# One tile of four gathered instead of copied in the last group of each lap of a message-passing layer

## The edit

`TILES` gives for each layer how many of the four tiles of the copied group are copied by columns: four in layers 0 to 2, as before, and three in layer 3. In layer 3 the copying engines take three columns of every quad of edges instead of four (15 and 9 at each position), and `held` has 384 columns. GpSimd gathers the fourth tile with one indirect DMA into the ninth slot of `gat`, after the gathers of the group before it; `gathered_value` counts it. For the copied group TensorE waits for `held` and for the gather, multiplies 256 and 128 columns of `held` by `Wm1a`, and transposes the gathered tile into the last 128 columns of `pre`.

```diff
--- before.py
+++ after.py
@@ -32,6 +32,8 @@
 QUADS = GE // QUAD
 ACT_QUADS = 80
 AHEAD = 3
+
+TILES = [J, J, J, 3]
 
 
 _BLOCKS = [("Wpre", D), ("Wm2", D), ("We", D), ("Wm1a", D), ("Wm1b", D), ("W1_0", D), ("W1_1", D),
@@ -356,7 +358,8 @@
         def gathered_value(g, l):
 
             if g.slot(SLOTS) == SLOTS - 1:
-                return lap_value(g, l, 16 * J)
+                before = 16 * LAPS * sum(2 * J - TILES[k] for k in range(l))
+                return g.uses(LAP).value(16 * (2 * J - TILES[l]), before + 16 * (2 * J - TILES[l] if copied(g, l) else J))
             return slot_value(g, l, 16 * J)
 
         def is_general(eng):
@@ -526,9 +529,9 @@
                                compare_op=ALU.not_equal, fill=1.0, base=0,
                                channel_multiplier=1).then_inc(pool_consts, 1)
 
-            def gather(table, to, indices, done):
-
-                for j in range(J):
+            def gather(table, to, indices, done, tiles=range(J)):
+
+                for j in tiles:
                     pool.indirect_dma_start(
                         out=gat[:, to, j * D:(j + 1) * D], out_offset=None, in_=table,
                         in_offset=bass.IndirectOffsetOnAxis(ap=idx[:, indices, j:j + 1], axis=0),
@@ -536,7 +539,7 @@
 
             def gather_group(l, table, g, early=False):
                 q = gat_slot(g, l)
-                if copied(g, l):
+                if copied(g, l) and TILES[l] == J:
                     return
                 if g.slot(SLOTS) == 0:
                     pool.wait_ge(idx_loaded[g.slot(LAP) // SLOTS], lap_value(g, l, 16))
@@ -545,7 +548,7 @@
                 elif not early:
                     pool.wait_ge(window_added, g.value(1, l * G + 1))
                 pool.nop(nofuse=True)
-                gather(table, q, g.slot(LAP), gathered[q])
+                gather(table, q, g.slot(LAP), gathered[g.slot(SLOTS)], range(TILES[l] if copied(g, l) else 0, J))
 
 
             for g in range(SLOTS):
@@ -682,19 +685,18 @@
                                 pe.wait_ge(hid_ready, g.value())
                             if copied(g, l):
                                 pe.wait_ge(rows_made, lap_value(g, l))
-                            else:
-                                pe.wait_ge(gathered[g.slot(SLOTS)], gathered_value(g, l))
+                            pe.wait_ge(gathered[g.slot(SLOTS)], gathered_value(g, l))
                             pe.wait_ge(hotT_ready, g.value(1, 1))
                             for h in range(2):
                                 half = slice(h * WIN, (h + 1) * WIN)
                                 pe.matmul(pre[0:D, h, 0:GE // 2], bwin[half, rs, :], hotT[half, b, :],
                                           start=True, stop=False)
-                            for h in range(2 if copied(g, l) else 0):
-                                mm = pe.matmul(pre[0:D, h, 0:GE // 2], wt("Wm1a"),
-                                               held[:, h * (GE // 2):(h + 1) * (GE // 2)], start=False, stop=True)
-                            for j in range(0 if copied(g, l) else J):
+                            if copied(g, l):
+                                pe.matmul(pre[0:D, 0, 0:2 * P], wt("Wm1a"), held[:, 0:2 * P], start=False, stop=True)
+                                pe.matmul(pre[0:D, 1, 0:P], wt("Wm1a"), held[:, 2 * P:3 * P], start=False, stop=False)
+                            for j in range(TILES[l] if copied(g, l) else 0, J):
                                 mm = pe.matmul(pre[0:D, j // 2, j % 2 * P:(j % 2 + 1) * P],
-                                               gat[:, g.slot(SLOTS), j * D:(j + 1) * D], ident[:, :],
+                                               gat[:, gat_slot(g, l), j * D:(j + 1) * D], ident[:, :],
                                                start=False, stop=(j % 2 == 1), is_transpose=True)
                             mm.then_inc(pre_ready, 1)
                         g = s.back(2)
@@ -850,7 +852,7 @@
                 following = node_numbers(mine[0])
                 for quad, after in zip(mine, mine[1:] + [None]):
                     nodes, following = following, node_numbers(after) if after else None
-                    for place, node in zip(quad, nodes):
+                    for place, node in list(zip(quad, nodes))[0:TILES[l]]:
                         ins = act.activation(cols[0:D, column(place):column(place) + 1],
                                              XT[l][:, bass.ds(node, 1)], ACT.Identity)
                 if position % SLOTS == SLOTS - 1:
@@ -862,7 +864,7 @@
                     act.wait_ge(act_copied, lap_value(g, l, 2, plus=2))
                     act.wait_ge(dve_copied, lap_value(g, l, 2, plus=2))
                     act.wait_ge(pre_ready, g.uses(LAP).value(LAP, SLOTS))
-                    act.activation(held, cols[0:D, :], ACT.Identity).then_inc(rows_made, 1)
+                    act.activation(held[:, 0:TILES[l] * P], cols[0:D, 0:TILES[l] * P], ACT.Identity).then_inc(rows_made, 1)
                     act.wait_ge(rows_made, lap_value(g, l))
                     act.sem_inc(cols_used, 1)
                     return
```

## What the kernel has to compute

```python
def _L3_gnn_ref(h, Wm1, bm1, Wm2, bm2, Wu1, bu1, Wu2, bu2, drop_mask, src, dst):
    n = h.shape[0]
    e = jnp.concatenate([h[src], h[dst]], axis=-1)
    e = jax.nn.relu(e @ Wm1 + bm1) @ Wm2 + bm2
    e = e * drop_mask                      # edge_attr_96 here
    m = jax.ops.segment_sum(e, dst, num_segments=n)
    z = jnp.concatenate([h, m], axis=-1)
    return jax.nn.relu(z @ Wu1 + bu1) @ Wu2 + bu2
...
x = _layernorm(x + _L3_gnn_ref(...), axis=-1)
```

## Baseline

| | us |
|---|---|
| time, median of 3 runs (lowest to highest) | 8237.96 (8235.3 to 8243.45) |
| profiled execution: its time, its span | 8245.59, 8243.8 |
| GpSimd busy | 6008.7 (73%) |
| TensorE busy (weight loads) | 5014.5 (61%) (4022.0, 49%) |
| ScalarE busy | 4855.7 (59%) |
| VectorE busy | 4543.0 (55%) |

### One profiled run, no edit

The page is one execution under the profiler, slowest core; times in us unless marked ns, Lnnn a source line. Parts: engine busy times, 40 slices in busy tenths (PEclk is TensorE's granted clock), DMA queues, the critical chain, the costliest instruction groups (busy, mean ns, idle before and its releaser), DMA issues. The chain is left out here.

```text
span 8243.8 us, 223867 instructions
## 1 busy us (share of the span) xinstructions
PE 5014.5 (61%) x26302; PEld 4022.0 (49%) x26302; DVE 4543.0 (55%) x26676; ACT 4855.7 (59%) x34797; POOL 6008.7 (73%) x6357
## 2 busy tenths in 40 slices
PE   6888888888443443443433443344358888888888
PEld 5777677767333333333333333333346566565565
DVE  5555555556555555655544444444466666666565
ACT  5666666665555555555555555555556666666665
POOL 6777777775677777777677777777757777777775
PEclk9999999999999999999999999999999999998998
DMA  3222222221333333333211111111124444444443
GB/s 85 55 56 55 55 55 56 55 55 46 84 83 85 84 82 85 85 82 85 68 41 42 41 41 41 42 41 41 42 77 122 119 119 119 116 121 117 117 117 99
DMA packets 540945, 621.30 MB, mean 75 GB/s; under 512 B 249848, under 2 KB 425721, under 8 KB 539257
## 3 DMA queue, kind: packets, MB, share of 16 engines
q0 software_dynamic: 199680, 307.11, 16.9%
q1 hardware_dynamic: 339665, 296.85, 12.4%
q10 hardware_dynamic: 112, 4.92, 0.3%
HBM read 583.67 MB, written 24.58 MB: 74 GB/s over the span
## 5 line engine op out<-in xcount | busy, mean ns | idle before, releaser
L854 ACT ACTIVATE cols<-nodes_b 96x1 f32 x16640 | 1994.6, 194 | 1015.6 <-issue 962.7
L854 ACT ACTIVATE cols<-nodes_a 96x1 f32 x16640 | 1991.3, 194 | 965.2 <-issue 959.2
L605 PE MATMUL ps<-hot,msg 128*96 128x64 f32 x9984 | 1616.3, 331 | 1105.7 <-DVE nodes_b L1039 531.3
L605 PEld LDWEIGHTS ps<-hot,msg 128*96 128x96 f32 x9984 | 1497.2, 240 | 1517.9 <-issue 845.7
L532 POOL DMA_INDIRECT gat<-tab_a,idx x1560 | 1478.2, 948 | 561.2 <-issue 448.7
L532 POOL DMA_INDIRECT gat<-tab_h,idx x1560 | 1518.6, 973 | 485.6 <-issue 474.2
L532 POOL DMA_INDIRECT gat<-in_x,idx x1560 | 1473.3, 944 | 499.6 <-issue 463.0
L532 POOL DMA_INDIRECT gat<-tab_x,idx x1560 | 1473.7, 945 | 498.6 <-issue 473.6
L1014 DVE COPY cols<-nodes_b 96x1 f32 x9984 | 1203.3, 150 | 1055.0 <-issue 1054.2
L1014 DVE COPY cols<-nodes_a 96x1 f32 x9984 | 1202.2, 150 | 774.5 <-issue 774.0
L605 PE MATMUL ps<-hot,gat 128*96 128x64 f32 x3328 | 633.1, 372 | 1104.9 <-DMA gat<-tab_x,idx 690.5
(11 more groups left out here) (128 smaller groups left out, 3866.0 us busy)
## 6 DMA issues: line engine op xcount, KB each, us to landing
attr<-in_attr SPq DMA_DIRECT2D x832, 192.0 KB
drow<-in_dst_rows SPq DMA_DIRECT2D x832, 64.0 KB
attr<-in_attr0T SPq DMA_DIRECT2D x416, 64.0 KB
gat<-in_x,idx POOLq DMA_INDIRECT x1560
gat<-tab_h,idx POOLq DMA_INDIRECT x1560
gat<-tab_x,idx POOLq DMA_INDIRECT x1560
gat<-tab_a,idx POOLq DMA_INDIRECT x1560
bwin<-tab_b SPq DMA_DIRECT2D x832, 24.0 KB
```

The lines of the kernel that those rows point to most:

```text
L605: mm = pe.matmul(ps[b][0:D, 0:WIN], lhs[:, j * D:(j + 1) * D], hot[:, g.slot(4), j * WIN:(j + 1) * WIN], start=(j == 0), stop=(j == J - 1))
L854: ins = act.activation(cols[0:D, column(place):column(place) + 1], XT[l][:, bass.ds(node, 1)], ACT.Identity)
```

## Expected

No single engine was taken to bound layer 3, but a chain of waits through VectorE's copies, SyncE's loads and ScalarE's last copies; 1.8, 0.6 and 0.15 us gave 2.5 us a lap, 66 us in 26 laps: 8172 us, range 8130 to 8222.

## Timing with the edit

The kernel needs nearly the same time, 0.23% less.

| | us |
|---|---|
| before, median of 17 runs (lowest to highest) | 8239.52 (8235.3 to 8250.39) |
| after, median of 17 runs (lowest to highest) | 8220.57 (8203.1 to 8234.64) |
| after / before | 0.9977 (95% interval 0.9969 to 0.9984) |
| profiled execution after: its time, its span | 8203.1, 8201.2 |

What follows compares the result with a forecast made beforehand.

Steps and rivals of the forecast that it cites:

- copies beside SyncE's stretch: Layer 3, copies running alongside SyncE's row and window loads: removing them saves nothing, since SyncE's loads stay the same.
- the first part: Start of a layer 3 lap: five VectorE positions on the path save 1.8 us, held about 0.15 us.
- ScalarE's last position: End of a layer 3 lap, before held is written: five fewer ScalarE copies save 0.6 us a lap.
- The copies' cost: Layer 3 column copies: each occupies ScalarE or VectorE for 0.12 us.
- 61 gathers: GpSimd in a layer 3 lap, one gather added: 75.4 us at 1.24 us each, below the new lap of 76.8 us.
- The strongest way to the other side: GpSimd still loses 4.7 us to full buffers and limits the lap at 80.1 us, about 8260 us; slower overall: chance 0.08.
- the cap: GpSimd's 75.4 us of gathers a layer 3 lap limits the gain to 3.9 us a lap, or 100 us.

## Afterwards

### Why the prediction was right in direction and too large

**The main cause.** The kernel got 19 us faster (8239.52 to 8220.57 us, ratio 0.9977, 0.9969 to 0.9984), where 66 us were forecast. Up to the loads of the thirteenth group of a lap the shorter copies won 2.1 us, about what was forecast for that part, and 1.2 us of it was lost behind them. The groups, made faster, ran up against loads that SyncE could not issue as much sooner. TensorE then stood idle for 2.3 us, where it had been 0.3 us, and did the next piece of work partly at the lower of its two clock levels, 1.2 GHz, in every one of 20 laps looked at. With one of the four row and window loads of a group left out, the same change was worth 40.9 us (8201.51 to 8160.61 us), and the clock fell there in 5 laps of 20.

The table shows where it was won and lost. A lap has 16 groups; `hid` is ScalarE's step of a group, with the first of which a lap begins; `held` is the buffer to which ScalarE copies the finished columns once a lap; the window load is the last load that a group needs from SyncE before VectorE can make its one-hot matrix `hotT`; the window sum is the one for which the update of the nodes in that lap waits. Numbers are us, means of laps 5 to 24 of the two traces (over all laps they were 79.1 and 78.3 us long); the load counts as issued at the end of its issue.

| stretch of a lap | before | after | difference | forecast |
|---|---|---|---|---|
| copy to `held` to window load of group 13 issued | 65.4 | 63.3 | −2.1 | −1.95 |
| from there to `hotT` of group 13 | 1.8 | 2.1 | +0.4 | 0 |
| from there to the window sum | 4.7 | 5.8 | +1.0 | 0 |
| from there to the next copy to `held` | 7.5 | 7.4 | −0.2 | −0.6 |
| lap | 79.4 | 78.5 | −0.9 | −2.5 |

**The step that failed: copies beside SyncE's stretch were priced at nothing.** The prediction followed the chain of one lap, first through VectorE's copies and then through SyncE's loads, 4.0 us a group. For the first part, with `held`, it counted 1.95 us, and 2.1 us came. Of the copies that it removed beside SyncE's loads it said that they save nothing, since the loads stay the same. They saved nothing, but their removal was not free. Groups 6 to 11 went from 3.9 to 3.4 us each (five steps, 27.4 to 46.7 us after the first `hid` of the lap before, 25.9 to 43.0 us after). `hid` of the twelfth group came 4.0 us earlier, the window load of the thirteenth only 1.1 us (48.4 instead of 49.5 us). So TensorE ran out of work in front of the thirteenth group. After that wait its granted clock was 0.5 for 3.4 us, in each of 20 laps; before the change it stayed at 1.0 in all 20. The stretch to the window sum grew from 4.7 to 5.8 us: 1.0 us a lap, 27 us in 26 laps. The sum of the prediction had no term for it.

**Is it the clock, or the wait alone?** No run changed the clock by itself. But the run in which the attribute loads were moved to a later place in SyncE's order, with everything else as in the change, has laps of both kinds: ten in which the clock fell at the thirteenth group, with 5.9 us for this stretch and 78.6 us for the lap, and ten in which it did not, with 4.6 us and 77.0 us. TensorE's idle time just before was 2.0 us on average in the former and 1.8 us in the latter. So the wait alone does not lengthen this stretch, and the drop does, by the 1.0 us of the table or somewhat more. What decides whether the clock falls, these traces do not show. Over 1600 us of layer 3 the share of time at 1.2 GHz rose from 18.7% to 22.2%, and the mean granted clock fell from 0.91 to 0.89; the drop at the thirteenth group accounts for all of that rise.

**A second, smaller error: ScalarE's last position.** The prediction took 0.6 us off the end of the lap, because ScalarE has five copies fewer there. From the window sum to the copy to `held` the lap went from 7.5 to 7.4 us only. In the chain of a lap before the change, ScalarE's copies lie on this stretch; in the one after, TensorE's matmuls of the node update lie there. In the median lap the stretch took 7.4 us before the change too, so in most laps these copies were not what it waited for.

**A third: the load itself.** `hotT` of the thirteenth group followed the issue of its window load by 1.8 us before and 2.1 us after, and VectorE waited for window loads in both kernels (13.6 and 65.2 us in 1600 us). Why it came 0.4 us later after the change is open.

**Why the loads could not come sooner.** SyncE waited for others for 8.6 us of a lap of 79.1 us before the change and for 7.5 us of 78.3 us after it, and was at work on its own instructions in the rest: 70.5 and 70.8 us. It had little to give. When the attribute load of a group was merely moved two groups later in SyncE's order, so that the row loads behind it no longer waited for a window sum, the kernel with the change took 8190.66 us, ratio 0.9946 (0.9930 to 0.9963) to the kernel before, with the same loads of the same size.

**The copies' cost was read rightly.** A copy occupies its engine for 0.12 to 0.13 us after the change as before, and a quarter fewer of them run. `held` shrank from 0.62 to 0.51 us a lap, 0.11 us where 0.15 was estimated.

**GpSimd was sized rightly and set aside rightly.** The forecast gave 75.4 us a lap for 61 gathers, below the lap. With the added gather left out the kernel took 0.9973 of the time before, against 0.9977 with it, so the gather costs nothing measurable as long as SyncE is behind. The strongest way to the other side, GpSimd as the new limit with 8260 us, did not come. But the cap is real: with SyncE relieved of a load, GpSimd's gathers ran back to back at 1.25 us, 76.3 us of a lap of 76.5 us. This is probably one reason why even then 41 and not 66 us came out; what the copies would give with neither limit was not tried.

**What was luck.** That 8220.57 us still lies just inside the stated range, 8130 to 8222 us, is luck: a loss at the loads stood neither in the sum nor among the rivals.

### What to carry to other kernels

Before counting work off the path as free to remove, ask where the engines that become faster will stop next, and what the stop costs. Here they stopped at a load, and TensorE came out of the stop at the lower clock. Look also at the slack of the engine that alternates on the chain: how much of each period it waits, and how soon its product is used after it arrives. An engine whose sequencer only issues DMAs has no busy time in the profile and can still hold up the others, so take its period minus its waits as its work. The order of the loads in such a queue is worth a try before work is moved between engines: a load that waits for a late buffer holds back all behind it. And add up a lap stretch by stretch in both kernels: a total hides that one stretch won 2.1 us and others lost 1.2 us.

### What the runs showed of the hardware

- A load is not over when its issue ends. In the chain the issue of a window load's second half starts at 7069.11 us, other such issues take 0.47 to 0.54 us, and the load has landed 2.26 us after that start. The Trainium skill, "Perfetto Trace Analysis", section "Per-instruction lifecycle: what the profiler-reported window actually captures", says that the data movement of a DMA lies outside the window that the profile gives its instruction; this trace agrees.
- Fewer DMA instructions for the same bytes were not cheaper: with the four row and window loads of a group issued as two, the kernel with the change took 8517.54 us instead of 8220.57 us, and `hotT` of the thirteenth group started 5.7 us after the issue of its window load instead of 2.1 us. In its chain a window load landed 7.15 us after the start of its issue.
- The place of one load in a queue weighed about as much as a quarter of the layer's column copies: moving the attribute load took the ratio to the kernel before from 0.9977 to 0.9946; 3,328 fewer copies, with a gather a lap in their place, had taken it from 1 to 0.9977.
- A stop of TensorE can cost more than its own length. With the change it stood idle for 2.3 us on average in front of the thirteenth group, and the granted clock then was 0.5, 1.2 GHz, for 3.4 us in each of laps 5 to 24. With the attribute load moved, laps with 1.6 to 2.6 us of idle time came out either way: 78.6 us for the lap where the clock fell, 77.0 us where it did not.
